# Attention kernel on eight cores: the attention stage's transfers cut into 256 to 512 KB pieces, each issued at a step of its own

## The edit

Before, SyncE issued head h+1's K, Q and V loads in one go at the first query block of head h. They are now twelve pieces of 256 KB (V in four), six in each of the head's second and third query blocks, each behind a wait for an exponential step (`s_p32`), three steps apart. The loads of the last stage's first operands (`ld_op`, 1 MB each, now two of 512 KB) and weights (`ld_use`), the store of a pair's output (1 MB, now four of 256 KB) and the spread of the inverse sums (two of 512 KB, now four of 256 KB, with a semaphore for each half of the columns) are cut and paced in the same way. The waits of the other engines are adapted to the new counts.

```diff
@@ TensorE, ScalarE, VectorE: counts
-                    tensor.wait_ge(s_vd[h % 2], 16 * (h // 2 + 1))
+                    tensor.wait_ge(s_vd[h % 2], 64 * (h // 2 + 1))
...
-                        tensor.wait_ge(s_xo[OP[P]], 16 * (pair_of(q) + 1))
+                        tensor.wait_ge(s_xo[OP[P]], 32 * (pair_of(q) + 1))
...
-                vector.wait_ge(s_rzb, 32 * (p + 1))
+                vector.wait_ge(s_rzb[half], 32 * (p + 1))
@@ SyncE: loads of a head
-            def ld_qk(h):
+            def ld_head(h, k):
                 i, b64 = h % 2, 64 * (h % 2)
-                if h >= 2:
+                if k == 0 and h >= 2:
                     sync.wait_ge(s_BC, (h - 1) * SPH // G)
-                for half in range(2):
-                    rows, ts = slice(64 * half, 64 * half + 64), slice(NQ * half, NQ * half + NQ)
-                    sync.dma_start(out=kh[i][rows, :], in_=KH_s[h // 2, b64:b64 + 64, ts]).then_inc(s_hd[i], 16)
-                    sync.dma_start(out=kl[i][rows, :], in_=KL_s[h // 2, b64:b64 + 64, ts]).then_inc(s_hd[i], 16)
-                    sync.dma_start(out=qh[i][rows, :], in_=QH_s[h // 2, b64:b64 + 64, :]).then_inc(s_hd[i], 16)
-                    sync.dma_start(out=ql[i][rows, :], in_=QL_s[h // 2, b64:b64 + 64, :]).then_inc(s_hd[i], 16)
-
-            def ld_v(h):
-                sync.dma_start(out=vh[h % 2][:], in_=V_s[h]).then_inc(s_vd[h % 2], 16)
+                if k < 8:
+                    half, t = divmod(k, 4)
+                    rows = slice(64 * half, 64 * half + 64)
+                    dst, src = ((kh, KH_s), (kl, KL_s), (qh, QH_s), (ql, QL_s))[t]
+                    ts = slice(NQ * half, NQ * half + NQ) if t < 2 else slice(0, NQ)
+                    sync.dma_start(out=dst[i][rows, :], in_=src[h // 2, b64:b64 + 64, ts]).then_inc(s_hd[i], 16)
+                else:
+                    cs = slice(8 * (k - 8), 8 * (k - 8) + 8)
+                    sync.dma_start(out=vh[i][:, cs], in_=V_s[h, :, cs]).then_inc(s_vd[i], 16)
@@ SyncE: store of a pair, start of the attention stage
             def st_ob(p):
                 sync.wait_ge(s_ah, 2 * (p + 1))
-                sync.dma_start(out=OB_s[p], in_=ob[p % 2][:]).then_inc(s_ost[p % 2], 16)
-
-            ld_qk(1)
-            ld_v(1)
-            for P in (2, 7, 4, 3):
-                ld_op(0, P)
-            for u in range(8):
-                ld_use(u)
+                for k in range(4):
+                    if p < DC - 1:
+                        sync.wait_ge(s_p32, NKP * (8 * p + 11) + 7 + 4 * k)
+                    cs = slice(512 * k, 512 * k + 512)
+                    sync.dma_start(out=OB_s[p, :, cs], in_=ob[p % 2][:, cs]).then_inc(s_ost[p % 2], 16)
@@ SyncE: spread of a pair's inverse sums
-                for j in range(2):
-                    sync.dma_start(out=rzb[64 * j:64 * j + 64, :],
-                                   in_=RZ_s[2 * p + j:2 * p + j + 1, :].broadcast_to([64, NQ])
-                                   ).then_inc(s_rzb, 16)
+                for half in range(2):
+                    hs = slice(1024 * half, 1024 * half + 1024)
+                    for j in range(2):
+                        if p < DC - 1:
+                            sync.wait_ge(s_p32, NKP * 8 * (p + 1) + 20 + 2 * half + j)
+                        sync.dma_start(out=rzb[64 * j:64 * j + 64, hs],
+                                       in_=RZ_s[2 * p + j:2 * p + j + 1, hs].broadcast_to([64, 1024])
+                                       ).then_inc(s_rzb[half], 16)
@@ SyncE: loop over the query blocks
             for n in range(NBLK):
                 h, qb = divmod(n, NQB)
-                if qb == 0 and 1 <= h < H - 1:
-                    ld_qk(h + 1)
-                    ld_v(h + 1)
-                if qb == 0 and h == H - 1:
+                if qb in (1, 2) and h < H - 1:
+                    for k in range(6):
+                        sync.wait_ge(s_p32, NKP * n + 7 + 3 * k)
+                        ld_head(h + 1, 6 * (qb - 1) + k)
+                if n in (3, 4):
+                    for k in range(4):
+                        sync.wait_ge(s_p32, NKP * n + 7 + 4 * k)
+                        ld_op(0, (2, 7, 4, 3)[2 * (n - 3) + k // 2], k % 2)
+                if n == 7:
+                    for u in range(8):
+                        sync.wait_ge(s_p32, NKP * n + 5 + 2 * u)
+                        ld_use(u)
+                if h == H - 1 and qb >= 1:
                     sync.wait_ge(s_BC, (h * SPH) // G)
-                    for P in (1, 6, 5):
-                        ld_op(0, P)
+                    for part in range(2):
+                        sync.wait_ge(s_p32, NKP * n + 7 + 6 * part)
+                        ld_op(0, (1, 6, 5)[qb - 1], part)
                 if n >= 8 and n % 8 == 3:
                     st_ob(n // 8 - 1)
                 st_zp(n)
```

More of the change, by code:

```diff
@@ L362, in build_nc @@
         s_rzs = sem("s_rzs")
-        s_rzb = sem("s_rzb")
+        s_rzb = [sem(f"s_rzb{i}") for i in range(2)]
         s_on = sem("s_on")
@@ L855, in first_copy @@
                 if q == 5:
-                    scalar.wait_ge(s_ost[1], 16 * (DC // 2))
+                    scalar.wait_ge(s_ost[1], 64 * (DC // 2))
                 if q >= 2 and first_layer(q - 2):
@@ L1261, in join @@
                 if p >= 2:
-                    vector.wait_ge(s_ost[p % 2], 16 * (p // 2))
+                    vector.wait_ge(s_ost[p % 2], 64 * (p // 2))
                 vector.tensor_tensor(out=ob[p % 2][mine:mine + 64, qb * 512:(qb + 1) * 512],
@@ L1656, in _ @@
                         sync.wait_ge(s_kst[j], 32 * (NKQ // 4))
-                    ld_qk(0)
+                    for k in range(8):
+                        ld_head(0, k)
                 if c == NCH - 1 and r == 11:
                     sync.wait_ge(s_vst[0], 16 * NCH)
-                    ld_v(0)
+                    for k in range(8, 12):
+                        ld_head(0, k)
             sync.wait_ge(s_mm, NT)
@@ L1670, in _, with ld_op @@
             sync.wait_ge(s_xsu, 128)
-            def ld_op(p, P):
-                sync.dma_start(out=ops[p][OP[P]][:].rearrange("p h c t -> p (h c t)"),
-                               in_=XO_s[p, OP[P]].rearrange("p h e -> p (h e)")).then_inc(s_xo[OP[P]], 16)
+            def ld_op(p, P, part):
+                sync.dma_start(out=ops[p][OP[P]][:, part].rearrange("p c t -> p (c t)"),
+                               in_=XO_s[p, OP[P], :, part]).then_inc(s_xo[OP[P]], 16)
             def ld_use(u):
@@ L1749, in _ @@
                     z_spread(n // 8)
-            sync.wait_ge(s_ost[0], 16 * (DC // 2))
+            sync.wait_ge(s_ost[0], 64 * (DC // 2))
             sync.wait_ge(s_BC, NS // G)
@@ L1773, in _ @@
                     for j in range(2):
-                        sync.wait_ge(s_ost[j], 16 * (DC // 2))
+                        sync.wait_ge(s_ost[j], 64 * (DC // 2))
                     ld_ob(0, 0)
@@ L1785, in _ @@
                     if v == end_of(15) + 3 + 3 * i:
-                        ld_op(1, Q)
+                        for part in range(2):
+                            ld_op(1, Q, part)
                 for q in range(16, 20):
```

## What the kernel has to compute

```python
def attn(x, qkv_w, qkv_b, proj_w, proj_b):      # B=4, N=4096, C=1024, 16 heads of 64
    qkv = jnp.einsum('bnc,dc->bnd', x, qkv_w) + qkv_b
    q, k, v = qkv.reshape(B, N, 3, 16, 64).transpose(2, 0, 3, 1, 4)
    attn = softmax(jnp.einsum('bhqd,bhkd->bhqk', q, k) * 64 ** -0.5)
    out = jnp.einsum('bhqk,bhkd->bhqd', attn, v).transpose(0, 2, 1, 3).reshape(B, N, C)
    return jnp.einsum('bnc,dc->bnd', out, proj_w) + proj_b

def ffn(x, Wr, br, W1, b1, W2, b2):             # top 2 of 8 experts, chosen per batch entry
    _, idx = top_k(x[:, 0, :] @ Wr + br, 2)
    h = gelu(jnp.einsum('bsd,bkde->bkse', x, W1[idx]) + b1[idx][:, :, None, :])
    o = jnp.einsum('bkse,bkef->bksf', h, W2[idx]) + b2[idx][:, :, None, :]
    return jnp.sum(o, axis=1) / 2

xn = layernorm(x)
return x + attn(xn, ...) + ffn(xn, ...)
```

## Baseline

| what | value |
|---|---|
| median time of 3 runs | 3258.32 us |
| profiled execution: its time | 3253.93 us |
| profiled execution: span of the slowest core (core 3) | 3252.3 us (all cores 3246.4 to 3252.3) |
| TensorE (PE) busy | 3207.7 us (99%) |
| VectorE (DVE) busy | 2197.5 us (68%) |
| ScalarE (ACT) busy | 1625.0 us (50%) |
| chain of waits, by engine | PE 95%, DVE 2%, DMA 2%, issue 1%, ACT 1% |
| bytes moved by DMA | 350.11 MB, 108 GB/s over the span |

### One profiled run, no edit

How to read it: one execution, slowest core, us unless ns; L and a number is a source line. 1 busy time by engine, 2 the same in 40 slices (tenths; PEclk the granted TensorE clock), 3 DMA queues, 4 the chain that set the end, 5 groups by cost and what they waited for, 6 DMA issues and landing times.

```text
span 3252.3 us, 66962 instructions; the slowest of 8 cores (3246.4 to 3252.3 us)
## 1 busy us (share of the span) xinstructions
PE 3207.7 (99%) x25736; PEld 1436.4 (44%) x25736; DVE 2197.5 (68%) x2397; ACT 1625.0 (50%) x1744; POOL 166.9 (5%) x141
## 2 busy tenths in 40 slices
PE   7999999999999999999999999999999999999999
PEld 3444444444444444444444444444444444444444
DVE  6555546666577888888788887877887536544463
ACT  3222223323377777777777777777776403121220
POOL 1122222221000000000000000000000000000000
PEclk9999999999999999999999999999999999999999
DMA  7486576987721210212202121021210643673342
GB/s 224 120 217 175 136 224 185 231 210 193 179 92 41 55 54 3 67 41 55 54 3 67 41 55 54 3 67 41 55 54 2 199 126 114 184 237 116 101 139 95
DMA packets 222149, 350.11 MB, mean 108 GB/s; under 512 B 27896, under 2 KB 140536, under 8 KB 215952
## 3 DMA queue, kind: packets, MB, share of 16 engines
q1 hardware_dynamic: 217104, 329.03, 36.6%
q0 software_dynamic: 4736, 16.80, 1.8%
HBM read 234.98 MB, written 110.78 MB: 106 GB/s over the span
## 4 chain that ended last, share of the span: by engine, by line
PE 95%; DVE 2%; DMA 2%; issue 1%; ACT 1%; SPq 0%; DVEq 0%; ACTq 0%
PE ps_s L506 21%; PE ps_a L527 10%; PE ps_c L559 7%; PE ps_s L610 5%; PE ps_s L614 5%; PE ps_s L612 5%; PE ps_a L549 5%; PE ps_x L527 5%; PE ps_s L479 3%; PE ps_s L481 3%; PE ps_s L480 3%; PE ps_x L549 2%; PE ps_s L475 2%; PE ps_s L476 2%; PE ps_s L477 2%; PE ps_a L479 1%
## 5 line engine op out<-in xcount | busy, mean ns | idle before, releaser
L1239 DVE SCALAR_TENSOR_TENSOR plo<-p 128x1024 bf16<-128x1024 f32 x1024 | 1190.1, 1216 | 318.2 <-ACT p L758 316.8
L758 ACT ACTIVATE p<-ps_s,nsh 128x1024 f32<-128x1024 f32 x1024 | 1133.1, 1114 | 420.2 <-PE ps_s L506 408.6
L527 PE MATMUL ps_a<-p,vh 64*128 64x512 bf16 x2752 | 630.6, 384 | 2.0 <-issue 1.7
L527 PE MATMUL ps_x<-p,vh 64*128 64x512 bf16 x1344 | 410.7, 384 | 0.0
L506 PE MATMUL ps_s<-qh,kl 64*128 64x512 bf16 x2048 | 400.8, 376 | 0.0
L506 PE MATMUL ps_s<-qh,kh 64*128 64x512 bf16 x2048 | 399.6, 377 | 1.1
L506 PE MATMUL ps_s<-ql,kh 64*128 64x512 bf16 x2048 | 399.9, 375 | 0.0
L610 PE MATMUL ps_s<-op,wr 128*128 128x512 bf16 x800 | 303.2, 379 | 3.8 <-DVE qb L1306 2.9
L614 PE MATMUL ps_s<-op,wr 128*128 128x512 bf16 x800 | 303.2, 379 | 0.0
L612 PE MATMUL ps_s<-op,wr 128*128 128x512 bf16 x800 | 303.2, 379 | 0.0
L527 PEld LDWEIGHTS ps_a<-p,vh 64*128 64x128 bf16 x2752 | 196.6, 94 | 161.7 <-issue 22.6
(11 more groups left out here) (255 smaller groups left out, 4374.5 us busy)
## 6 DMA issues: line engine op xcount, KB each, us to landing
wr<-WS_s SPq DMA_DIRECT2D x280, 256.0 KB, 2.8
WS_s<-wos SPq DMA_DIRECT2D x20, 1024.0 KB, 7.4
xn<-xN SPq DMA_DIRECT2D x32, 512.0 KB, 9.7
V_s<-vt SPq DMA_DIRECT2D x16, 1024.0 KB, 4.8
vh<-V_s SPq DMA_DIRECT2D x16, 1024.0 KB, 11.5
WS_s<-woa SPq DMA_DIRECT2D x20, 768.0 KB, 5.6
xt<-xT SPq DMA_DIRECT2D x14, 1024.0 KB, 16.4
op<-XO_s SPq DMA_DIRECT2D x14, 1024.0 KB, 9.7
```

The lines of the kernel that those rows point to most:

```text
L527: op = tensor.matmul(dst, vh[h % 2][rows, kp + 16 * j], pup[i % PRING][rows, j * 512:(j + 1) * 512, 1], start=(kp == 0 and j == 0), stop=( ...
L758: scalar.activation(out=p32[i % PRING][:], in_=ps_s[i % 2][:], func=AF.Exp, scale=0.125, bias=nsh[:, h // 2:h // 2 + 1]).then_inc(s_p32, 1)
L1239: vector.scalar_tensor_tensor(out=plo[i % PRING][:], in0=p32[i % PRING][:], scalar=PSCALE, in1=pup[i % PRING][:, :, 1], op0=ALU.mult, op1= ...
```

## Timing with the edit

Change in run time: -0.15%.

The changed kernel takes 3252.53 us (median of 22 runs) against 3258.36 us for the kernel before (22 runs): a ratio of 0.9985, 95% interval 0.9978 to 0.9992. Medians are of all runs; ratios compare only the runs in which no half of the chip ran at a lower clock. The profiled execution has a span of 3249.8 us on its slowest core (core 4; all cores 3242.6 to 3249.8), where the kernel before had 3252.3 us (3246.4 to 3252.3).

A forecast was written before the change was run, and what follows sets the result against it. The prediction took TensorE to bound the attention stage; 3 us of gaps and perhaps 1 us of slow matmul issue come back, so 3258.3 - 4 = 3254 us, between 3247 and 3262 us.

The forecast's parts named there:

- only its idle time and slow stretches can come back: Attention stage: TensorE busy 25.54 of 25.54 us where nothing bursts, so only time lost with the bursts can be regained.
- 4.1 us of "issue" gaps: Attention stage: TensorE waits of 2.4 us at the row sums and 1.7 us at the products with V.
- a quarter stays: Attention stage: paced pieces may leave one quarter of the 4.1 us of gaps, so 3 us come back.
- A further 1 us: Attention stage: 15 head loads slow matmul issue by less than 0.1 us each, perhaps 1 us regained.
- The late spread could hold up VectorE: Strongest way to a slower time: VectorE waits in each of seven pairs, about 1.5 us each beyond TensorE's slack, giving 3269 us.

## Looking back

### Why the prediction was right

**The main cause.** The kernel is faster by 0.15% (3258.36 to 3252.53 us, ratio 0.9985) because TensorE no longer runs out of instructions behind bursts of transfers. Before, at two places in the attention stage (about 1120 and 2144 us), 1 MB of inverse sums and 3 MB of the next head's operands were issued within 6 to 7 us; the instruction packets came 14.4 to 18.1 us apart there, where 10.6 us is the mean, and TensorE stood idle 2.6 to 4.5 us a core more than it does now. All 19 gaps of over 0.25 us before the change ended 1.4 to 1.7 us after an instruction packet had landed. With those loads moved by one line to the third query block, sizes unchanged, the gaps were gone and the stage took 1619.0 to 1619.5 us on the cores with a full clock, as after the whole change; with the pieces cut but issued in one go the gaps were there again (ratio 1.0008); with 3 MB of DRAM-to-DRAM copies more in each burst the kernel was 0.6% slower (ratio 1.0061) and TensorE idle for 5 to 20 us; with the changed kernel's head loads alone put back in one go, right behind the paced spread, one gap of 0.35 us was left. So it is the coincidence of spread and loads in the queue, and the piece size adds nothing measurable to the time. Whether the backlog or the rate of the transfers holds the packets up is open.

The Trainium skill fits in part. "Runtime: NRT & Kernel Launch", section "Instruction fetch mechanics", says that a sequencer fetches its instructions over a DMA queue of its own in 16 KiB blocks of 256, one ahead while another is executed, and that the cost is mostly hidden. The trace agrees on the blocks (214 packets, 3.51 MB on q8, so 16 KB each) and on "mostly"; what was not hidden is up to 2.0 us where a block came late. The same section gives TensorE room for 128 KiB of instructions; eight blocks at 10.6 us would last about 85 us (an estimate from that page's figure), yet here distances of 14.4 to 18.1 us were enough to stop it, and counting one packet for every 120.2 matmuls (an estimate), none had landed more than about 12 us before it was needed, which fits one block ahead; the measurement decides. "DMA: Bandwidth & Descriptors", section "Queues, rings and completion order", says that each DMA engine goes round between its queues packet by packet; by that rule alone a fetch would wait for one packet of the other queue at a time. At the gaps of the kernel before the late instruction packets took 1.3 to 1.4 us from their start to landing, as many others did, so that the delay lies before their start; no run shows where.

**Point by point.**
- *TensorE bounds the attention stage and only its idle time and slow stretches can come back.* Right: the stage fell from 1622.8 to 1619.0 us on the mean, and what follows it took 737.3 us in both kernels.
- *The slowest core has 4.1 us of "issue" gaps, which come through the arrival of instructions; 3 us come back, a quarter stays.* The mechanism held; nothing stayed. The idle time fell by 4.2 us on that core (core 3), from 4.4 to 0.2 us, and by 3.2 us on the mean of the eight.
- *A further 1 us because head loads slow matmul issue by less than 0.1 us each.* This step missed. On the mean the stage fell by 3.8 us and the gaps by 3.2 us, and 0.2 us more is the half clock of core 3; that leaves 0.4 us for slow issue or scatter (nothing on core 4, where both fell by 2.7 us, and some 1 us on cores 0 and 3). What the slowest stage had instead was 3.4 us at half the clock after a gap, 1.7 us in one place.
- *The late spread could hold up VectorE.* It did not: VectorE waited for the spread once, 0.8 us, and 1.9 us once before the change. The 256 KB pieces landed in 3.7 us (median).
- *3254 us, 0.1% faster.* Measured 3252.53 us: 5.8 us less in the medians, 4.9 us by the ratio, for 4 us predicted. It is luck in part that the sum came this near, as the gaps gave more than its 3 us (3.2 us on the mean of the cores, 4.2 us on core 3) and the slow issue less than its 1 us. Of the gain 3.8 us is the mean shortening of the stage; that the time is set by the slowest of eight cores, which had the longest gaps or a half-clock stretch, can make up the rest, but was not isolated.

### What to carry to other kernels

When TensorE has gaps put to "issue" and no semaphore, look at what was in the DMA queues just then and at the distance of the instruction packets. Two bursts that coincide can be separated by moving one issue; cutting them into pieces does nothing unless the pieces are also spaced. Then look whether the gap ends a fixed time after an instruction packet has landed (here 1.4 to 1.7 us). Such gaps were worth few microseconds here (0.1 to 0.2% of the time), and the larger ones showed at the same instruction on nearly all cores.

### What the runs showed of the hardware

A burst of 3 MB alone (15 to 17 us until it has landed) never stopped TensorE, with 1 MB of spread ahead of it two of seven did on nearly all cores and three more on one core or two, and 6 to 7 MB did at 5 to 12 places a core, up to 7.8 us. Every gap of over 0.25 us in the kernel before ended 1.4 to 1.7 us after an instruction packet of 16 KB had landed. An idle time of 1.7 us on one core was followed by 3.4 us at a granted clock of half, though most gaps of that length were not: the other cores had 1.5 to 2.0 us at the same place and kept theirs at 1.00.
